# Masking the causal diagonal after the exponential, on GpSimd, instead of before it by matmuls

### Which function is being tuned?

```python
def _attn(q_in, k_in, v_in, wq, bq, wk, bk, wv, bv, wo, bo, causal):
    ...
    scores = jnp.einsum('bqhd,bkhd->bhqk', Q, Kp) / jnp.sqrt(jnp.float32(HD))
    if causal:
        mask = jnp.tril(jnp.ones((Sq, Sk), bool))
        scores = jnp.where(mask, scores, -jnp.inf)
    a = jax.nn.softmax(scores, axis=-1)
    o = jnp.einsum('bhqk,bkhd->bqhd', a, V).reshape(Bq, Sq, Dm)
    return o @ wo + bo
...
x = _layernorm(x + _attn(x, x, x, sa_wq, ..., True), ln1_g, ln1_b)
```

### What was edited?

The triangle is no longer added in scores_b. There the exponential is taken of the whole diagonal block. Then GpSimd sets the elements above the diagonal (key later than query) to zero in `probs`, by two index selects for each head, each over two blocks of 128x128: the first after the head's second exponential, the second after its third. The value product waits for the selects of its four heads, by a semaphore of its own. GpSimd's program now runs by slot and head, with a unit's inverse root (`root`) and scaling (`norm`) placed between the selects at the heads where the other engines have these steps. The triangle added in scores_a stays.

```diff
--- before.py
+++ after.py
@@ -127,7 +127,6 @@
         ident, minus_half = kept.ident, kept.minus_half
         ident16 = sb("ident16", [P, P], BF16)
         causal_q = sb("causal_q", [P, P], BF16)
-        causal_k = sb("causal_k", [P, P], BF16)
         w = sb("w", [P, 4 * NL, P])
         cols = sb("cols", [P, 5 * NL])
         bqs = sb("bqs", [P, NL])
@@ -201,6 +200,7 @@
         a_taken = Count(sem("a_taken"), n_a)
         b_ready = Count(sem("b_ready"), n_b)
         p_ready = Count(sem("p_ready"), n_b)
+        masked = Count(sem("masked"), (0, 2 * H, 0))
         av_done = Count(sem("av_done"), (G,) * NL)
         o_kept = Count(sem("o_kept"), (PAIRS,) * NL)
         t_ready = Count(sem("t_ready"), (PAIRS,) * NL)
@@ -355,15 +355,12 @@
                 pool.memset(ident[:, :], 0.0).then_inc(s_made, 1)
                 pool.memset(minus_half[:, :], -0.5).then_inc(s_made, 1)
                 pool.memset(causal_q[:, :], 0.0).then_inc(s_made, 1)
-                pool.memset(causal_k[:, :], 0.0).then_inc(s_made, 1)
-                pool.wait_ge(s_made, 4)
+                pool.wait_ge(s_made, 3)
                 pool.affine_select(out=ident[:, :], in_=ident[:, :], compare_op=ALU.not_equal, fill=1.0, base=0,
                                    pattern=[[-1, P]], channel_multiplier=1).then_inc(s_made, 1)
 
                 pool.affine_select(out=causal_q[:, :], in_=causal_q[:, :], compare_op=ALU.is_ge, fill=LOW, base=0,
                                    pattern=[[-1, P]], channel_multiplier=1).then_inc(s_made, 1)
-                pool.affine_select(out=causal_k[:, :], in_=causal_k[:, :], compare_op=ALU.is_ge, fill=LOW, base=0,
-                                   pattern=[[1, P]], channel_multiplier=-1).then_inc(s_made, 1)
 
 
             @block.vector
@@ -377,7 +374,7 @@
                     dve.memset(ctx_t[b][:, :], 0.0).then_inc(s_low, 1)
                 for c in range(2):
                     dve.memset(v_aug[c][:, :, :, :], 0.0).then_inc(s_low, 1)
-                dve.wait_ge(s_made, 5)
+                dve.wait_ge(s_made, 4)
                 dve.tensor_copy(ident16[:, :], ident[:, :]).then_inc(s_low, 1)
                 dve.wait_ge(s_low, 11)
                 for c in range(2):
@@ -402,7 +399,7 @@
 
             @block.tensor
             def _(pe):
-                pe.wait_ge(s_made, 5)
+                pe.wait_ge(s_made, 4)
                 pe.wait_ge(s_first, 16 * 4)
                 for i in range(4):
                     last = pe.transpose(bank[0][:, i * P:(i + 1) * P], w_raw[:, i, :], ident[:, :])
@@ -491,10 +488,20 @@
                 def over_tiles(row):
                     return row.to_broadcast([P, QC, P])
 
+                def mask(u, h):
+
+                    for i, (first, step, items) in enumerate(((P_AT[0], P_AT[1] - P_AT[0], 2), (P_AT[3], P_AT[2] - P_AT[3], 3))):
+                        p_ready.wait(pool, u, len(B_ITEMS) * h + items)
+                        at = probs[:, h % 8, first:first + 2 * step].rearrange("p (c n) -> p c n", c=2)[:, :, 0:P]
+                        pool.affine_select(out=at, in_=at, compare_op=ALU.is_ge, fill=0.0, base=0, pattern=[[0, 2], [1, P]],
+                                           channel_multiplier=-1).then_inc(masked.sem, 1)
+
+                def root(u):
+                    var_eps.wait(pool, u, 1)
+                    pool.tensor_tensor(rstd[:, :], var[:, :], minus_half[:, 0:QC], ALU.pow).then_inc(rstd_ready.sem, 1)
+
                 def norm(u):
                     x, l = x_res[batch(u)], layer(u)
-                    var_eps.wait(pool, u, 1)
-                    pool.tensor_tensor(rstd[:, :], var[:, :], minus_half[:, 0:QC], ALU.pow).then_inc(rstd_ready.sem, 1)
                     z_ready.wait(pool, u, QC)
                     pool.tensor_tensor(x[:, :, :], z[:, :, :], over_tiles(rows[:, 3 * l + 1:3 * l + 2, :]), ALU.mult)\
                         .then_inc(x_scaled.sem, 1)
@@ -519,8 +526,14 @@
                 for l in range(NL - 1):
                     pool.tensor_tensor(beta_bo[:, l, :], rows[:, 3 * l + 2, :], rows[:, 3 * l + 3, :], ALU.add).then_inc(s_beta, 1)
                 pool.wait_ge(s_beta, NL - 1)
-                for u in range(UNITS):
-                    norm(u)
+                for k in range(SLOTS):
+                    for h in range(H):
+                        if 0 <= k - 1 < UNITS and layer(k - 1) == 1:
+                            mask(k - 1, h)
+                        if 0 <= k - 2 and ("var", k - 2) in steps(k, h):
+                            root(k - 2)
+                        if 0 <= k - 2 and ("z", k - 2) in steps(k, h):
+                            norm(k - 2)
 
 
             @block.scalar
@@ -820,10 +833,8 @@
                     if l == 1:
                         dst = score_bank(u, len(B_ITEMS) * h + n)
                         for kc, at in B_ITEMS[n][0]:
-                            pe.matmul(dst[:, at:at + S - P * kc], k_stack[c][0:ROWS_B, h, kc * P:(kc + 1) * P],
-                                      q_stack[c][0:ROWS_B, h, kc * P:S], start=True, stop=False,
-                                      skip_group_check=True)
-                            last = pe.matmul(dst[:, at:at + P], ident16[:, :], causal_k[:, :], start=False, stop=True,
+                            last = pe.matmul(dst[:, at:at + S - P * kc], k_stack[c][0:ROWS_B, h, kc * P:(kc + 1) * P],
+                                             q_stack[c][0:ROWS_B, h, kc * P:S], start=True, stop=True,
                                              skip_group_check=True)
                         last.then_inc(b_ready.sem, 1)
                     i = (h // 4) * 5 + h % 4
@@ -855,6 +866,8 @@
                         if g == 0:
                             v_kept.wait(pe, u, 1)
                         p_ready.wait(pe, u, (g + 1) * n_b[l] // G)
+                        if l == 1:
+                            masked.wait(pe, u, (g + 1) * 2 * H // G)
                         if g % 2 == 0 and u + g >= 1:
                             pe.wait_ge(o_kept.sem, u * PAIRS + g // 2)
                     for j in range(4):
```

### What did one profiled run look like?

The page is one execution under the profiler, slowest core; times in us unless marked ns, Lnnn a source line. Parts: engine busy times, 40 slices in busy tenths (PEclk is TensorE's granted clock), DMA queues, the critical chain, the costliest instruction groups (busy, mean ns, idle before and its releaser), DMA issues. The chain is left out here.

```text
span 741.7 us, 12587 instructions
## 1 busy us (share of the span) xinstructions
PE 608.5 (82%) x4268; PEld 372.3 (50%) x4268; DVE 504.2 (68%) x1434; ACT 431.1 (58%) x849; POOL 66.0 (9%) x78
## 2 busy tenths in 40 slices
PE   3063979978899999999999889851999996999980
PEld 1031433433355655665544344331788885888860
DVE  4053758676979888887768778426676765677666
ACT  2011545653346665666766555622899995999960
POOL 4310011010010101001011011020000000000001
PEclk9999999997989999999999999975899998999995
DMA  3675252463452555433244341600000000000001
GB/s 78 105 93 87 58 87 53 64 104 72 75 77 68 80 75 88 67 58 53 54 63 80 70 73 20 210 20 0 0 1 1 1 0 0 0 0 0 0 0 57
DMA packets 57124, 38.80 MB, mean 52 GB/s; under 512 B 23587, under 2 KB 54795, under 8 KB 57068
## 3 DMA queue, kind: packets, MB, share of 16 engines
q1 hardware_dynamic: 56300, 37.17, 29.1%
q0 software_dynamic: 768, 0.92, 0.9%
HBM read 28.93 MB, written 8.32 MB: 50 GB/s over the span
## 5 line engine op out<-in xcount | busy, mean ns | idle before, releaser
L565 ACT ACTIVATE probs<-bank 128x512 f32<-128x512 f32 x352 | 181.4, 561 | 109.7 <-PE bank L832 73.5
L671 DVE TENSOR_REDUCE neg_max<-bank 128x2 f32<-128x320 f32 x256 | 111.7, 483 | 77.3 <-PE bank L801 76.9
L1130 DVE TENSOR_TENSOR h_lo<-hidden,h_hi 128x512 fp32r<-128x512 f32 x128 | 87.5, 689 | 63.8 <-ACT h_hi L1157 63.8
L667 DVE TENSOR_REDUCE neg_max<-bank 128x1 f32<-128x128 f32 (+3 forms) x256 | 108.2, 481 | 27.0 <-PE bank L805 26.9
L867 PE MATMUL bank<-probs,v_aug 128*32 128x512 f32 (+3 forms) x1024 | 120.3, 544 | 1.5 <-ACT probs L565 0.9
L801 PE MATMUL bank<-w 73*128 73x160 bf16 (+4 forms) x384 | 74.4, 279 | 41.5 <-DMA w<-mask_rows 28.1
L1156 ACT ACTIVATE hidden<-e_bank,b_e 128x512 f32<-128x512 f32 x128 | 89.3, 698 | 17.6 <-PE e_bank L1174 14.3
L1157 ACT ACTIVATE h_hi<-e_bank,b_e 128x512 fp32r<-128x512 f32 x128 | 89.3, 698 | 0.0
L801 PE MATMUL bank<-k_stack,q_stack 73*128 73x160 bf16 (+4 forms) x384 | 69.8, 261 | 16.5 <-DMA k_stack<-mask_rows 12.0
L1172 PE MATMUL e_bank<-x_hi,w_hi 128*128 128x512 f32 x128 | 54.2, 423 | 20.8 <-DVE w_lo L1109 20.8
L801 PEld LDWEIGHTS bank<-w 73*128 73x128 bf16 x384 | 34.6, 105 | 71.4 <-DMA w<-mask_rows 29.2
(11 more groups left out here) (173 smaller groups left out, 931.2 us busy)
## 6 DMA issues: line engine op xcount, KB each, us to landing
w<-q_pieces SPq DMA_DIRECT2D x108, 64.0 KB
q_stack<-q_pieces SPq DMA_DIRECT2D x108, 64.0 KB
q_pieces<-pieces SPq DMA_DIRECT2D x36, 128.0 KB, 2.4
w<-k_pieces SPq DMA_DIRECT2D x12, 192.0 KB
k_stack<-k_pieces SPq DMA_DIRECT2D x12, 192.0 KB
w<-in_L_xattn_e_w SPq DMA_DIRECT2D x1, 2048.0 KB, 9.2
k_pieces<-pieces SPq DMA_DIRECT2D x12, 128.0 KB, 2.4
w<-k_pieces SPq DMA_DIRECT2D x24, 60.0 KB
```

Of the source, the lines that this page charges most:

```text
L565: act.activation(probs[:, h % 8, at:at + n], bank[B_BANKS[b_ready.index(u, i) % len(B_BANKS)]][:, 0:n], ACT.Exp)\
L667: last = dve.tensor_reduce(neg_max[c][:, q, h:h + 1], src[:, at:at + n_k], AX.X, ALU.max, negate=True)
L671: last = dve.tensor_reduce(neg_max[c][:, q:q + 2, h:h + 1], src[:, :].rearrange("p (t n) -> p t n", t=2)[:, :, 0:KCTX], AX.X, ALU.max, neg ...
L1130: dve.tensor_tensor(h_lo[:, r, :], hidden[:, r, :], h_hi[:, r, :].bitcast(F32), ALU.subtract)\
```

### What were the times without the change?

| | us |
|---|---|
| time before, median of 3 runs (744.38 to 749.88) | 744.91 |
| span of the profiled execution (no other time of that execution is recorded) | 741.7 |
| TensorE busy | 608.5 (82%) |
| TensorE weight loads busy | 372.3 (50%) |
| VectorE busy | 504.2 (68%) |
| ScalarE busy | 431.1 (58%) |
| GpSimd busy | 66.0 (9%) |

### What did the forecast say?

TensorE was taken as the first bound of the causal layer's scores, VectorE next, 15% behind. From 744.9 us, 7.5 saved by removed matmuls and 1 added for the selects gave 738.4 us, range 731 to 744.

### Faster or slower?

New time over old: 0.9911, so faster.

The kernel after the change takes 739.16 us (median), the kernel before on the same chips 745.94 us: a ratio of 0.9911, 95% interval 0.9883 to 0.9938, or 5 to 9 us less. The forecast was 738.4 us.

The account below looks back on a forecast made before the run.

Parts of the forecast that it names:

- Each triangle matmul holds the array for about 0.06 us, 15 us in all: Causal layer's scores: 256 removed matmuls, each holding TensorE about 0.06 us, 15 us in all, 3.7 us in each batch.
- Half of it stays: Causal layer: half of the 15 us of removed TensorE work was estimated to reach the end, 7 to 8 us.
- The split by heads: Causal layer: heads without a value product become bound by ScalarE and VectorE; those with one keep the saving.
- TensorE waits 0.62 us for an exponential in the kernel before: Causal layer before the change: TensorE already waits at times, 0.62 us, for the exponentials to free a bank.
- The selects cost 1 to 2 us, of which the sum took 1: Value products of 16 groups of four heads: waits for GpSimd's selects, 0.1 us each on average, 1 to 2 us.
- The feared 16 to 20 us: Rival: value products wait about 1 us per group, GpSimd's normalisation wait delays others; 748 us; slower by over 1%: 0.11.

### Why was the prediction right?

The main cause of the saving: 256 matmuls that added the triangle are gone from TensorE, which was the bound of the causal stage, and about half of their time reached the end. The causal stage fell from 166.0 to 157.9 us and the kernel from 745.94 to 739.16 us (forecast: 738.4). The main cause of the missing half, where it was tested: VectorE, which reduces the maxima, became the next bound.

It was tested in the two middle slots of the causal layer. A slot is the time from one batch's first scores to the next batch's; in these two, scores with queries on the partitions (from which VectorE takes maxima) and scores with keys on the partitions (of which ScalarE takes exponentials) are both causal, 128 of the removed matmuls stood there, and TensorE was busy 87.27 of 87.40 us. They fell from 87.4 to 82.7 us; with the matmuls put back beside the selects they took 87.3 us, so they repeat to about 0.1 us.

**Each triangle matmul holds the array for about 0.06 us, 15 us in all: right.** With the maxima and exponentials taken over half of their columns in both kernels, the change saved 7.5 us in the two slots (86.8 to 79.3 us), 0.058 us for each of the 128 matmuls. The length of its record, 0.22 us, would have given four times as much. On the Trainium skill's page "TensorE: Matmul & The Clock Gate", the section "Back-to-back issue gap" gives about 81 ns for a matmul of 128 columns in a stream with weight loads, and about 56 ns for the isolated gap; an estimate by the first is 10.4 us for the two slots. The measurement decides: 58 ns, weight loads included.

**Half of it stays: right in size, half right in reason.** The half was an estimate with no sum behind it, so its size is partly luck. The forecast said that heads without a value product become bound by ScalarE and VectorE, and that those with one keep the saving. The engine is VectorE alone: of 7.5 us, 4.7 came in the two slots, and the other 2.8 came back when the maxima alone were halved (82.7 to 79.9 us; the kernel before gained at most 0.6 us by lighter engines), and none when the exponentials alone were (82.9 us). The split by heads was wrong too. From each head's first score with keys on the partitions to the next head's, the 16 heads without a product kept 2.5 of 3.7 us and the 16 with one 2.1. An undisturbed head became 0.24 us shorter, which is its four matmuls. The thirteenth head of each slot, which has part of a product, became 0.47 us longer (3.93 to 4.40 us) and took 3.42 us with the maxima halved: there VectorE has another batch to normalise between the maxima. These two heads alone took back 1.4 of the 2.8 us.

For the other slots the cause is less sure. In the first, 1.8 of 3.7 us came; the kernel after waited there for maxima too, but the run with lighter maxima had a wait for a load and a low granted clock at its start (0.50 from 216 to 220 us), and cannot be compared. In the last, the maxima are those of the next layer and were never halved; lighter exponentials gave 34.4 to 33.8 us, hardly more than two profiles with whole ones differ by (34.0 and 34.4).

**TensorE waits 0.62 us for an exponential in the kernel before: misread.** The row was idle time of the weight loads, not of the array. The weights loaded at 305.05 us came behind a value product that had started at 304.27 and streamed for 0.85 us, to 305.12:

```profile
304.27 0.85 PE L867 MATMUL bank<-probs,v_aug 128*32 128x384 f32 x8
```

With maxima and exponentials halved in the kernel before, which should have removed such waits, the two slots went from 87.4 only to 86.8 us, and the idle time of the weight loads that an exponential is said to end was unchanged. First as it was, then with the halves (total us, times, longest):

```profile
PEld bank L823 <- ACT probs L565: 8.9, 21, 0.6
...
PEld bank L824 <- ACT probs L565: 8.9, 21, 0.6
```

The kernel before had almost no wait on TensorE to lose; that these exponentials do not hold it up could have been read from it.

**The selects cost 1 to 2 us, of which the sum took 1: about right, but not where it was charged.** The forecast charged 0.1 us on average at the products of each of 16 groups of four heads. TensorE waited for selects twice in the kernel after, 0.28 us in the last causal slot and 0.66 us just after the last causal score, and nowhere else. In the two middle slots they cost nothing that shows: 82.6 us with no mask at all, 82.7 with the selects. A select of two blocks takes 0.42 us and mostly ends while TensorE makes other scores. The feared 16 to 20 us did not come: without any mask the kernel's ratio to before is 0.9925, with the selects 0.9911. With selects added to the kernel before and nothing taken away, the two slots took 87.3 us, as without. That kernel as a whole was 1.1% slower (interval 0.2% to 2.0%). Its profile shows the loss outside these slots: 5.0 us after the last causal score, in a stretch that varies by itself, and 3.9 us in the stage, nearly all at its start, behind a wait for a load and a low granted clock that a run without selects has too. Whether the selects have a part in that was not settled.

### What carries over to other kernels?

A matmul's worth is the distance to the next start, not its record, and the most that taking it away can bring is that distance times the count, where TensorE is full. What arrives was set here by the engine with the next-highest busy share in that stage (VectorE at 35.6 of 42 us), so look for that one first, and then for the place where it has other work in a burst: half of the loss in two slots lay in one head of each. Idle time of the weight loads is a wait of TensorE only where the matmul row itself has a gap; check whether a product is still streaming. Work moved to an idle engine behind a queue of other work cost almost nothing here, because its consumer comes a head later.

### What did the runs show of the hardware?

GpSimd's selects and some VectorE steps hold each other up when they meet. Six subtractions of 128x512 in the causal stage, each with two operands in SBUF, before and then after:

```profile
L656 DVE TENSOR_TENSOR pieces<-rest,pieces 128x512 bf16<-128x512 f32 x6 | 4.2, 692 | 0.2
```

```profile
L669 DVE TENSOR_TENSOR pieces<-rest,pieces 128x512 bf16<-128x512 f32 x6 | 4.6, 772 | 0.2
```

They went from 692 to 772 ns, and nine selects that met VectorE's steps of this kind, or a conversion between them, took 0.46 to 0.85 us instead of 0.41. The maxima, which read PSUM, did not change (682 and 680 ns for 512 columns). On the Trainium skill's page "SBUF — State Buffer", the section "SBUF: two separate sides" says that a VectorE operation with two SBUF inputs and a GpSimd operation that reads SBUF exclude each other, and that the one that starts first keeps the port for its whole instruction. The trace agrees: a subtraction that began at 268.18 us took its usual 0.68 us, and the select that began at 268.46 took 0.66 us and ended 0.27 us after it. The loser waits only for what is left of the other, so its record grows by less than the other's whole length; outside the causal layer a subtraction that met a GpSimd step of 1.26 us took 1.44 us instead of 0.69. In the two middle slots all of this is worth no more than the 0.1 us between 82.6 and 82.7.
